# Two-layer gated cross-attention and expert kernel: order of loads in the preparation of the first attention

**Profiler page.** One profiled execution on the slowest core, in us unless ns is written; L12 is line 12 of the kernel. 1 busy time (PEld: TensorE's weight loads), 2 busy tenths in 40 slices (PEclk: granted clock), 3 DMA queues, 4 the chain that ended last, 5 costly groups with the idle time before them and its releaser, 6 DMA issues. The chain is left out here.

```text
span 2901.8 us, 82200 instructions
## 1 busy us (share of the span) xinstructions
PE 2618.3 (90%) x32664; PEld 1564.2 (54%) x32664; DVE 2005.0 (69%) x6348; ACT 1448.7 (50%) x2248; POOL 1387.3 (48%) x1227
## 2 busy tenths in 40 slices
PE   4679999999988659999999999999999999996598
PEld 3433333333345636666666666666666666664365
DVE  3468888888865667776766767767677667662655
ACT  2247777777755035545446445455464454443122
POOL 2000000000001037887888878878888788885100
PEclk8689999999998869999999999999999999997799
DMA  5521111111100020000000000000000000001000
GB/s 151 152 90 22 26 23 25 22 26 23 25 24 8 22 80 7 19 13 7 19 13 6 18 13 8 24 7 19 13 7 19 13 7 8 7 2 52 0 0 14
DMA packets 109630, 75.20 MB, mean 26 GB/s; under 512 B 43907, under 2 KB 101579, under 8 KB 108752
## 3 DMA queue, kind: packets, MB, share of 16 engines
q1 hardware_dynamic: 109264, 70.08, 8.7%
HBM read 56.61 MB, written 13.43 MB: 24 GB/s over the span
## 5 line engine op out<-in xcount | busy, mean ns | idle before, releaser
L1508 ACT ACTIVATE a_probs<-psS 128x1024 f32<-128x1024 f32 (+1 forms) x448 | 431.4, 963 | 609.8 <-PE psS L1389 606.4
L645 ACT ACTIVATE a_probs<-psS 128x1024 f32<-128x1024 f32 (+2 forms) x512 | 443.2, 866 | 207.7 <-PE psS L586 207.3
L1825 POOL TENSOR_TENSOR a_acc<-a_acc,a_probs 128x512 f32<-128x512 f32 x320 | 407.0, 1272 | 193.4 <-ACT a_probs L1508 183.8
L1412 PE MATMUL psX<-a_probs,a_values 128*64 128x256 f32 x3328 | 443.4, 384 | 0.0
L672 DVE CUSTOM_DVE_ANT_0 a_junk<-psT,a_mask 128x384 f16<-128x384 f32 (+1 forms) x683 | 378.1, 573 | 61.5 <-PE psT L562 41.6
L1827 POOL TENSOR_TENSOR a_acc<-a_acc,a_probs 128x512 f32<-128x512 f32 x320 | 407.0, 1272 | 25.1
L1669 DVE CUSTOM_DVE_ANT_0 a_junk<-psT,a_mask 128x400 f16<-128x400 f32 (+1 forms) x513 | 281.9, 572 | 139.0 <-PE psS L1364 74.1
L1669 DVE CUSTOM_DVE_ANT_0 a_junk<-psS,a_mask 128x400 f16<-128x400 f32 (+1 forms) x511 | 281.2, 572 | 133.5 <-PE psT L1364 73.4
L989 POOL MEMSET r_ones<- 128x128 f16 x1 | 0.2, 205 | 695.2 <-POOLq L719 695.2
L1412 PEld LDWEIGHTS psX<-a_probs,a_values 128*64 128x64 f32 x3328 | 223.6, 137 | 103.4 <-issue 28.8
L1799 POOL TENSOR_TENSOR a_klo<-a_kt,a_khi 128x400 f16<-128x400 f32 (+1 forms) x256 | 242.6, 948 | 18.9 <-ACT a_khi L1560 18.9
(11 more groups left out here) (342 smaller groups left out, 5605.9 us busy)
## 6 DMA issues: line engine op xcount, KB each, us to landing
a_kd<-p_kst SPq DMA_DIRECT2D x24, 416.0 KB, 3.1
a_wq<-in_wq SPq DMA_DIRECT2D x64, 128.0 KB, 2.1
a_keys<-a_kd SPq DMA_DIRECT2D x96, 75.0 KB
p_ctx<-in_ctx SPq DMA_DIRECT2D x8, 768.0 KB
a_ctx<-in_ctx SPq DMA_DIRECT2D x8, 768.0 KB
a_queries<-a_lowest SPq DMA_DIRECT2D x256, 0.5 KB, 2.0
p_mask_raw<-in_mask_t SPq DMA_DIRECT2D x16, 224.0 KB, 4.4
a_queries<-a_qd SPq DMA_DIRECT2D x64, 52.0 KB
```

Of the source, the lines that this page charges most:

```text
L645: nc.scalar.activation(dst, src, ACT.Exp).then_inc(exp_done, 1)
L1412: ins = nc.tensor.matmul(w.sums[n % 2][64 * hd:64 * hd + 64, 0:T], w.values[:, n % 2, c, 64 * hd:64 * hd + 64], w.probs[:, k % RING1, 2 * ...
L1508: nc.scalar.activation(dst, src, ACT.Exp).then_inc(exp_done, 1)
L1825: nc.gpsimd.tensor_tensor(acc, acc, src[:, :, 0, :], ALU.add).then_inc(sum_step, 1)
```

**Old kernel.**

| | before |
|---|---|
| median of 3 runs | 2907.51 us (2904.9 to 2911.35) |
| profiled execution | 2903.99 us, span 2901.8 us |
| TensorE busy (matmul) | 90% |
| VectorE / ScalarE / GpSimd busy | 69% / 50% / 48% |
| mean DMA rate over the span | 26 GB/s |
| DMA rate in the first two of 40 slices of the span | 151 and 152 GB/s |

**Computes.**

```python
def _L0_xattn_ref(query, key, value, ..., key_padding_mask, attn_mask, Wq, bq, Wk, bk, Wv, bv, Wo, bo):
    q = (query @ Wq.T + bq).reshape(B, T, H, D).transpose(0, 2, 1, 3)   # B 8, T 256, H 16, D 8
    k = (key @ Wk.T + bk).reshape(B, S, H, D).transpose(0, 2, 1, 3)     # S 1601
    v = (value @ Wv.T + bv).reshape(B, S, H, D).transpose(0, 2, 1, 3)
    scores = jnp.einsum('bhtd,bhsd->bhts', q, k) * scale
    scores = scores + attn_mask[None, None, :, :]
    scores = jnp.where(key_padding_mask[:, None, None, :], -jnp.inf, scores)
    probs = jax.nn.softmax(scores, axis=-1)
    out = jnp.einsum('bhts,bhsd->bhtd', probs, v)
    return out.transpose(0, 2, 1, 3).reshape(B, T, E) @ Wo.T + bo

x = x + jnp.tanh(g_xattn[0]) * _L0_xattn_ref(_layernorm(x), ctx, ctx, ...)
x = x + jnp.tanh(g_ffn[0]) * _L0_ffn_ref(_layernorm(x), ...)
x = x + jnp.tanh(g_xattn[1]) * _L1_xattn_ref(_layernorm(x), ctx, ctx, ...)
x = x + jnp.tanh(g_ffn[1]) * _L1_ffn_ref(_layernorm(x), ...)
```

**Patch.** The load of context nb + 2 stands ahead of the key stores of round nb, where it stood behind them, and waits until the transposes of context nb are done. The first quarter of the transposed mask is loaded after the query stores of round 0, where it was loaded ahead of the rounds; its buffer is now a part of `xT`. The attention mask of `attend0` is in a buffer of the outer scope, is loaded by SyncE in round 5 of `prepare0`, and is clamped there by GpSimd, where it was loaded at the start of `attend0` and clamped by VectorE. SyncE's wait for the last key stores moves from the end of `prepare0` to the start of `attend0`, behind the issue of two small loads.

```diff
--- before.py
+++ after.py
@@ -202,6 +202,8 @@
         w.keys = sb("a0_keys", [P, KEPT0 * 4, WIDE], F16)
         w.queries = sb("a0_queries", [P, KEPT0, 4, T], F16)
         w.mask_t = sb("a0_mask_t", [P, QUARTERS, T], F16)
+        w.attn_mask = sb("a0_mask", [P, TT, 4, BANK])
+        w.keys_stored = [s.sem(f"p0_keys_stored{i}") for i in range(2)]
         w.kd = nc.dram_tensor("a0_kd", (B, AUG - 1, H, KW), F16, kind="Internal").ap()
         w.qd = nc.dram_tensor("a0_qd", (AUG, H, TOK), F16, kind="Internal").ap()
         w.group_loaded = [s.sem(f"a0_group_loaded{i}") for i in range(KEPT0)]
@@ -238,7 +240,8 @@
 def prepare0(nc, m, s, dram, w):
 
     ctx_ready = [s.sem(f"p0_ctx_ready{i}") for i in range(2)]
-    keys_stored = [s.sem(f"p0_keys_stored{i}") for i in range(2)]
+    keys_stored = w.keys_stored
+    attn_loaded, attn_clamped = s.sem("p0_attn_loaded"), s.sem("p0_attn_clamped")
     t_free = [s.sem(f"p0_t_free{q}") for q in range(4)]
     kv_free = [s.sem(f"p0_kv_free{q}") for q in range(4)]
     t_full, kv_full, keys_hi = (s.sem(f"p0_{n}") for n in ("t_full", "kv_full", "keys_hi"))
@@ -255,8 +258,8 @@
 
         ctx, ctxT = sb("p0_ctx", [P, 2, SC, E]), sb("p0_ctxT", [P, 2, KW])
         kst = sb("p0_kst", [P, 2, 2, KW], F16)
-        raw = sb("p0_mask_raw", [P, per_round, T])
         xT, q32 = sb("p0_xT", [P, TOK]), sb("p0_q32", [P, 2, BANK])
+        raw = xT[:, 0:per_round * T].rearrange("p (n t) -> p n t", t=T)
         qst, bq, lows = sb("p0_qst", [P, 2, TOK], F16), sb("p0_bq", [P, 1]), sb("p0_lows", [P, 1])
         pad8, pad16 = sb("p0_pad8", [B, KW], U8), sb("p0_pad16", [B, KW], F16)
 
@@ -265,7 +268,7 @@
             def _(sp):
                 def load(nb):
                     if nb >= 2:
-                        sp.wait_ge(t_full, 4 * (nb - 1))
+                        sp.wait_ge(t_full, 4 * nb)
                     sp.dma_start(ctx[:, nb % 2, 0:FULL, :], dram["ctx"][nb, 0:FULL * P, :]
                                  .rearrange("(c p) d -> p c d", p=P)).then_inc(ctx_ready[nb % 2], 16)
                     sp.dma_start(ctx[0:REST, nb % 2, FULL, :],
@@ -274,6 +277,8 @@
                 def load_mask(r):
                     if r > 0:
                         sp.wait_ge(mask_step, 3 * r)
+                    else:
+                        sp.wait_ge(kv_full, 4)
                     for half in range(2):
                         for part in range(2):
                             p0 = 64 * half + 32 * part
@@ -285,7 +290,6 @@
                 load(1)
                 sp.dma_start(pad8[:, :], dram["pad"]).then_inc(pad_loaded, 16)
                 sp.dma_start(lows[:, :], dram["lows"]).then_inc(mask_loaded, 16)
-                load_mask(0)
                 sp.dma_start(w.qd[DATA:AUG, :, :], dram["query_rows"].unsqueeze(1).to_broadcast([2, H, TOK])
                              ).then_inc(rows_stored, 16)
                 sp.wait_ge(zeroed, 2)
@@ -295,13 +299,13 @@
                                  dram["key_rows"][j:j + 1, 0:n].unsqueeze(1).to_broadcast([1, KEPT0 * 4, n])
                                  ).then_inc(const_loaded, 16)
                 for nb in range(B):
+                    if nb + 2 < B:
+                        load(nb + 2)
                     for q in range(4):
                         sp.wait_ge(kv_free[q], 2 * nb + 2)
                     for r, part in enumerate((0, 1, 0)):
                         sp.dma_start(w.kd[nb, D0 * r:D0 * (r + 1), :, :].rearrange("d h c -> (d h) c"),
                                      kst[:, nb % 2, part, :]).then_inc(keys_stored[nb % 2], 16)
-                    if nb + 2 < B:
-                        load(nb + 2)
                     if nb == 0:
                         sp.wait_ge(padded, 1)
                         sp.dma_start(w.kd[:, PAD_ROW, :, :], pad16[:, :].unsqueeze(1).to_broadcast([B, H, KW])
@@ -311,8 +315,10 @@
                         for r, part in enumerate((0, 0, 1)):
                             sp.dma_start(w.qd[D0 * r:D0 * (r + 1), :, :].rearrange("d h t -> (d h) t"),
                                          qst[:, part, :]).then_inc(rows_stored, 16)
-                    if 1 <= nb < len(rounds):
+                    if nb < len(rounds):
                         load_mask(nb)
+                    if nb == B - 3:
+                        sp.dma_start(w.attn_mask[:, :, :, :], dram["attn_mask"]).then_inc(attn_loaded, 16)
                     if nb == B - 2:
                         sp.wait_ge(rows_stored, 16 * 5)
                         sp.wait_ge(const_loaded, 16 * 4)
@@ -320,8 +326,6 @@
                         for g in range(2):
                             load_keys0(sp, w, g)
                             load_queries0(sp, w, g)
-                for i in range(2):
-                    sp.wait_ge(keys_stored[i], 48 * (B // 2))
 
             @block.tensor
             def _(pe):
@@ -485,6 +489,10 @@
                     pool.wait_ge(q_hi, q + 1)
                     nc.gpsimd.tensor_tensor(qst[:, 1, q * BANK:(q + 1) * BANK], q32[:, q % 2, :],
                                             qst[:, 0, q * BANK:(q + 1) * BANK], ALU.subtract).then_inc(q_lo, 1)
+                pool.wait_ge(attn_loaded, 16)
+                nc.gpsimd.tensor_scalar(w.attn_mask[:, :, :, :], w.attn_mask[:, :, :, :], FAR, -FAR, ALU.min,
+                                        ALU.max).then_inc(attn_clamped, 1)
+                pool.wait_ge(attn_clamped, 1)
 
 
 def attend0(nc, m, s, dram, w):
@@ -492,15 +500,14 @@
     a_full, a_read, max_done, b_full = (s.sem(f"a0_{n}") for n in ("a_full", "a_read", "max_done", "b_full"))
     exp_done, pv_done, out_taken = (s.sem(f"a0_{n}") for n in ("exp_done", "pv_done", "out_taken"))
     fold_full, bias_added = s.sem("a0_fold_full"), s.sem("a0_bias_added")
-    const_loaded, mask_loaded, cleared, clamped = (
-        s.sem(f"a0_{n}") for n in ("const_loaded", "mask_loaded", "cleared", "clamped"))
+    const_loaded, cleared = s.sem("a0_const_loaded"), s.sem("a0_cleared")
     max_stored = [s.sem(f"a0_max_stored{i}") for i in range(2)]
     GROUP_LOADS = 16 * 6
     with ExitStack() as stack:
         def sb(name, shape, dt=F32):
             return stack.enter_context(nc.sbuf_tensor(name, shape, dt))
 
-        mask = sb("a0_mask", [P, TT, 4, BANK])
+        mask = w.attn_mask
         probs = sb("a0_probs", [P, 2, SC, T])
         turned = m.xn[:, 0:8, :].rearrange("p (n a) d -> p n (a d)", a=2)
         junk, top = sb("a0_junk", [P, 3, PIECE[0]], F16), sb("a0_top", [P, 2, TT, 4])
@@ -528,9 +535,10 @@
                         sp.dma_start(queries[r:r + 1, buf, hh, :].rearrange("o (p t) -> o p t", t=TT),
                                      lowest[:, n % 4:n % 4 + 1, :]).then_inc(max_stored[n % 2], 16)
 
-                sp.dma_start(mask[:, :, :, :], dram["attn_mask"]).then_inc(mask_loaded, 16)
                 sp.dma_start(stackq[:, :], dram["stackq"]).then_inc(const_loaded, 16)
                 sp.dma_start(fold[:, :], dram["fold0"]).then_inc(const_loaded, 16)
+                for i in range(2):
+                    sp.wait_ge(w.keys_stored[i], 48 * (B // 2))
                 for it in ITERATIONS:
                     g = it // 4 + 2
                     if it >= 0 and it % 4 < 2 and g < GROUPS0:
@@ -681,9 +689,6 @@
                                             negate=True).then_inc(max_done, 1)
 
                 nc.vector.memset(m.psX[:, :, :], 0.0).then_inc(cleared, 1)
-                dve.wait_ge(mask_loaded, 16)
-                nc.vector.tensor_scalar(mask[:, :, :, :], mask[:, :, :, :], FAR, -FAR, ALU.min, ALU.max).then_inc(clamped, 1)
-                dve.wait_ge(clamped, 1)
                 for n in range(HEADS):
                     for i in range(8):
                         row_max(n, i)
```

**Outcome.** The edit saved 1.1% of the run time.

The changed kernel takes 2872.86 us (median of 4 runs, 2871.81 to 2876.23); the kernel before, measured beside it, 2906.2 us. The ratio is 0.9888, 95% interval 0.9873 to 0.9902: 33.3 us less. In a later comparison it was 2872.17 against 2904.52 us.

The account below looks back on a forecast made before the run. The prediction took TensorE's waits for contexts in the preparation as the bound; 26 us from the rounds, 3 at their end and 5.4 at the attention block's opening sum to about 34.5 us: 2873 us, range 2863 to 2886.

Parts of the forecast that it names:

- The rounds of the preparation: From 46 to 155 us: contexts a round ahead gain 16 us in three rounds, about 7 and 5 elsewhere, 28 us.
- The reason for taking off 2 us: In the rounds: the same bytes in less time bring the DMA near 288 GB/s, so 28 us becomes 26.
- The end of the preparation: Last stores to next block: up to 6 us to gain, counted as 3 because of GpSimd's 9 us clamp.
- The opening of the attention block: Block start to first maxima: 10.4 us becomes about 5 without mask load and clamp, 5.4 us gained.
- Nothing behind gives it back: Stages behind the first maxima: they lose none of the 34.5 us, since TensorE is nearly full there.
- The slower end of the forecast: SyncE's queue delays contexts, and a late attention mask holds the block open 40 us: about 2915 us; slower given 0.03.

Follow-up runs that it names:

- the parts alone: Kernel before with only the attention mask loaded and clamped early (first mask quarter moved too): 2900.87 us; with only the store wait moved later: 2902.32 us.

**Why the prediction was right.**

The forecast was 2873 us, from 34.5 us of gain; measured were 2872.86 us and 33.3 us. The main cause is what was forecast: contexts loaded a round ahead, so that TensorE waits far less for them. With that part alone in the kernel before, it took 2874.4 us, 31.1 us of gain against 33.3 for the whole; with that part alone taken out of the changed kernel, 2894.6 us. In the traces the first maximum of the attention, up to which the change acts, moves by 29.9 us when this part is put in and by 29.7 us when it is taken out, of 37.1 us in all. That the total came so close is partly luck: up to the first maximum the change gained more than the 34.4 us that the terms add up to, and the stages behind lost 3.8 us of it, where the forecast had nothing. So each term is judged for itself.

- **The rounds of the preparation, forecast at 28 us less 2 for a busier DMA: measured 27.3** (24.9 in a second trace). The last key stores were issued by 129.89 us instead of 157.15. By the starts of the transposes, contexts 2 and 3 together brought 1.9 us (72.97 to 71.08) where 5 were expected, contexts 4 to 6 another 16.0 where 16 were, and context 7 another 9.6 where 7 were. The forecast had the transposes follow the last matmuls at once, with VectorE's mask work as the next limit. The first half was too simple: TensorE's waits of 6.7 to 7.9 us shrank to 2.3 to 5.2 for contexts 4 to 6, since their loads stand in SyncE's queue behind a mask quarter that waits for VectorE. The second half fits the rows, if the quarter's load is counted with the work: 7 to 7.7 us of loading and 4.3 us of work make the round of 11 to 12 us. With contexts two rounds ahead and no such waits left, the quarters still followed each other after 10.6 and 11.5 us. No run gave them a second buffer.
- **The reason for taking off 2 us was not borne out.** The DMA was thought to come near a full rate of 288 GB/s, worked out from the share and rate of the kernel before. With 4.9 MB of contiguous copies added, it moved 301 GB/s from 66 to 106 us and 369 GB/s from 106 to 130, and the kernel took 2 to 3 us more, not the 18 that a full DMA would ask. What took something back was order. The first mask quarter, now behind the query stores, held VectorE for 13.78 us; with that quarter alone moved ahead again, the last stores came 3.6 us earlier and the kernel took 2867.5 us. The load of context 3 too stands behind the query stores, and TensorE waited 16.58 us for it; with contexts 2 and 3 and that quarter ahead of them, it did not wait.
- **The end of the preparation, forecast at 3 us: measured 5.5.** The next block started 0.4 us after the last stores were issued, where it was 5.9 us. The forecast held GpSimd's clamp of the attention mask for 9 us, by the 4.49 us that an addition of two tensors takes for 2048 elements. The clamp reads one tensor: 3.60 us for 4096 elements, and it was done at 128.01, before the issue of the last stores began (128.37). Done twice, it left the time at 2873.1 us. The Trainium skill, "GPSIMD Engine Reference", section 4.1 Engine selection, says that operations of two inputs are about two times slower on GpSimd than on VectorE and that those of one input run at roughly line rate. The trace agrees in that the clamp of one input takes 0.88 ns an element against 2.19 for the addition of two; VectorE's clamp of the same size took 2.29 us.
- **The opening of the attention block, forecast at 5.4 us: measured 4.3.** From the block's start to the first maximum it takes 6.1 us instead of 10.4. What is left is mostly the landing of two small loads behind the last key stores: with them loaded in the preparation too, it takes 1.6 us. The last two terms belong together. With only the wait for the last key stores moved behind the first loads of the block, the block started at once, but its mask load then queued behind the stores: 3.5 us gained in the trace of it, and 2902.3 us in all.
- **"Nothing behind gives it back": wrong in the profiled run.** The first maxima lead by 37.1 us, the span by 30.8. Of the 6.3 us, 4.0 are lost in one stretch around the first feed-forward part, 262.65 us long against 258.61, at a granted clock of 0.82 against 0.85. A second trace of the same changed kernel has 259.14 us there at 0.84. In 14 traces of the kernels of this case the stretch took 258.0 to 259.8 us ten times and 261.7 to 262.7 four times, each time with the same VectorE time within 1.2 us. The Trainium skill, "TensorE: Matmul & The Clock Gate", Part 1, says that the clock gate's window runs freely, and that the number of matmuls at the low clock when a kernel starts therefore varies from run to run; the two traces of one kernel agree in that the low-clock time varies, in a stretch far from the start. The rest, 2 us, is spread over the remaining stages (1.2 of it in the first attention, at a clock of 0.97 against 0.98).
- **The slower end of the forecast did not come.** It supposed that contexts would wait behind mask parts and stores, and that a late attention mask with a slow clamp would hold the block open for 40 us. The first did happen, in small, with the 16.58 us for context 3. The second did not: the attention mask's load was issued at 113.14 and clamping began at 124.41, 4 us before the issue of the last stores began.

**What to carry to other kernels.**

Where each round waits for a load that is issued at the end of the round before, ask first for the earliest moment at which its buffer is free: here that was a full round earlier, and moving that load with its wait was, put into the kernel before alone, worth 31 of 33 us. Then read the issuing queue as one line of people: what stands behind stores that nobody needs yet, or behind a load that waits for another engine, is late with them. Here putting the first mask quarter, contexts 2 and 3 and two small constants ahead and the query stores last gave another 16 us (2856.6 us, ratio 0.9827, interval 0.9813 to 0.9840); the last of these steps has no gain of its own that is clear of the spread. Waits and loads at a block's border share one limit: the parts alone gained 7.4 and 3.5 us there, both together 9.8. And judge an edit at the start of a long kernel by marks right behind it as well as by the total: from the first maximum to the end, the 14 traces took between 2728 and 2735 us, as much spread as several of the edits were worth.

**What the runs showed of the hardware that was not expected.**

- The DMA share is no gauge of what is left. At a share of 0.96 the engines moved 258 GB/s; in the same trace, from 106 to 130 us, a share of 0.84 went with 299 GB/s; with contiguous copies between DRAM places added, shares of 1.06 and 1.03 went with 301 and 369 GB/s.
- The time to issue a transfer can depend far more on its place in the queue than on the transfer. In the changed kernel three query stores were issued in 8.27 us (2 from 49.48 and 1 from 53.65, done at 57.75), and at a later place in 1.82 us. With them gone from there, the context load that stood in their place took 6.36 us. Everything behind such an issue in the queue waits. Just ahead of the slow place, in each of these traces, the store of the padding rows was issued; whether that is the cause, no run shows.
- The low-clock time of one and the same program differs from run to run by more than some edits are worth: 262.65 us at a granted clock of 0.82 and 259.14 us at 0.84 for the same stretch.
- GpSimd clamps 128x4096 float32 in 3.60 us, in every trace that has this clamp; VectorE took 2.29 us.
